# Pairwise feature products in 64-column matmuls, with the next tile turned first

## The chip, the cores and the metric

The kernel runs on one core of one Trainium2 chip. The metric is the device time of one execution in microseconds (us), as the median of several runs. All arithmetic and all data are float32.

## The reference

The input `sparse` has 16384 samples of 26 features of 128 numbers each; `dense` has 16384 x 128. For every sample the kernel forms the 325 products of two different features and puts three things side by side in a row of the output:

```
emb = sparse_features.reshape(B, 26, 128)
gram = jnp.einsum('bfd,bgd->bfg', emb, emb)
interactions = gram[:, _IU, _JU]          # pairs f < g, 325 of them
return jnp.concatenate([sparse_features, interactions, dense_features], axis=1)
```

An output row has 3328 + 325 + 128 = 3781 numbers. Every input number is copied to the output, so far more bytes than sums are needed.

## The kernel before

The batch is cut into 128 tiles of 128 samples, one sample to a partition. `row_buf` holds 12 tiles (slots) in SBUF, each with room for the 3328 sparse numbers and the 325 products of a sample. A load writes the sparse part of a slot from DRAM, and a store writes the whole slot (sparse and products, 3653 numbers per row) to the output; the dense part goes from DRAM to DRAM in a transfer of its own. The loops run over groups of 12 tiles, with the 12 slots of a group written out in the code of SP, VectorE (DVE), ScalarE (ACT) and GpSimd (POOL).

- **SP** issues twelve loads at the start. Then, for each tile in order, it waits until the tile is packed and issues its store (L108), and after it the load of the tile seven further on (L104, `AHEAD` = 7), which waits until the tile that was in that slot has been stored (L103). Both kinds share one queue. The first five tiles have no load behind their store, so the thirteenth load follows the sixth store.
- **TensorE (PE)** turns the features: `turn` makes 26 transposes of 128x128 (L141), in eight chunks of three or four, each into one of four PSUM banks. `products` (L146 to L155) then does, for a quad of four samples (32 quads to a tile, the four i of each), one matmul per sample: the sample's 32 columns of features are the stationary operand and 25 of them are streamed. The four samples of a quad lie in four column groups of the array. The trace has 256 matmul records and 256 weight loads for the 128 matmuls of a tile, and 26 of each for a turn. The order of PE is turn(0), then for every tile: products(t), turn(t+1). The loop over tiles is a real loop; the twelve variants of turn, one for each slot, stand behind one another in its body, and branches (L167, L170) choose one.
- **ACT and DVE** copy the turned chunks out of PSUM into `emb_t`, where the samples of a quad stand side by side (L216, L185). ACT has five of the eight chunks and DVE three. There is one `emb_t`, so products(t) must end before the copies of tile t+1, and products(t) waits for all copies of tile t (L148).
- **DVE** turns the products of a tile in blocks of 32x32 from PSUM to `gram_rows`, so that a sample has its products in its own partition: one instruction on 128 partitions (L191). `gram_rows` has two buffers.
- **POOL** packs: 25 small copies from `gram_rows` into the slot (L243), after which the store may go, and it issues the dense transfer of the tile (L245).

## Time and profile before

| | before |
|---|---|
| median of 3 runs (lowest to highest) | 1168.26 us (1167.65 to 1170.12) |
| the profiled execution's own time | 1167.95 us |
| its span, first to last instruction | 1166.4 us |
| mean granted TensorE clock | 0.926 of 2.4 GHz |
| busy share of the span | PE 65%, PE weight loads 62%, DVE 31%, ACT 29%, POOL 43% |
| moved by the DMA engines | 466.44 MB, mean 400 GB/s |

The DMA share is the mean over the sixteen DMA engines of the core. An engine of the core that is idle has a releaser in the rows, the event that ended its wait. SPq is SP's sequencer: an SPq row of DMA_DIRECT2D is the issue of a transfer, and a long one is an issue that could not be finished at once. "issue" in the chain of waits is time in which the engine waited for nothing that the profile shows. The quiet time around the span is 1167.95 - 1166.4 = 1.55 us.

### The profile page before, as it was taken

The page shows a single profiled execution, that of the slowest core. Times are in us where ns is not written, and L with a number is a line of the kernel's source. Part 1 is how long each engine was busy: PE and PEld are TensorE (multiplying, and loading weights), DVE is VectorE, ACT ScalarE, POOL GpSimd, SP SyncE. Part 2 cuts the span into 40 slices and gives each one's busy share as a digit, 9 for nine tenths or more (in the row PEclk, how much of TensorE's full clock was granted, in tenths as well). Part 3 has the DMA queues.
Part 4 walks back from the last instruction along what each step waited for, and adds up shares of the span by engine and source line. Part 5 has one row for each costly group of instructions (what it writes and reads, how often), then busy time and mean ns, then how long its engine had stood idle before and what let it go on. Part 6 is the DMA issues. An engine that isn't in the chain of part 4 may idle for free.

```text
span 1166.4 us, 81616 instructions
## 1 busy us (share of the span) xinstructions
PE 763.7 (65%) x36096; PEld 723.1 (62%) x36096; DVE 366.6 (31%) x513; ACT 343.6 (29%) x641; POOL 498.8 (43%) x3334
## 2 busy tenths in 40 slices
PE   4477777667666676666666766766666666666670
PEld 4466676656665666566656666666666666665660
DVE  1133333333323332323232333323333233323330
ACT  2133333323322332233223322322233223322330
POOL 1255555444444444444444434444454344444441
PEclk8799999998999989999999999989999899999996
DMA  9989999999999999999999999999999999999953
GB/s 388 419 334 409 415 420 418 425 425 422 422 419 422 425 420 424 423 424 420 423 420 412 410 401 408 404 402 410 413 405 397 410 401 412 402 405 402 405 230 148
DMA packets 41018, 466.44 MB, mean 400 GB/s; under 512 B 6144, under 2 KB 6144, under 8 KB 8192
## 3 DMA queue, kind: packets, MB, share of 16 engines
q1 hardware_dynamic: 36864, 457.52, 94.9%
q0 software_dynamic: 4096, 8.40, 2.0%
q14 instruction: 53, 0.43, 0.1%
q8 instruction: 5, 0.08, 0.0%
HBM read 226.49 MB, written 247.79 MB: 407 GB/s over the span
## 4 chain that ended last, share of the span: by engine, by line
DMA 55%; PE 16%; SPq 14%; issue 5%; POOL 4%; ACT 2%; DVE 1%; POOLq 0%; DVEq 0%
DMA row_buf<-sparse_dram 55%; SPq L108 11%; PE turned_ps L141 9%; PE gram_ps L154 7%; POOL row_buf L243 4%; SPq L104 3%; ACT emb_t L216 2%; DVE gram_rows L191 1%; POOL out_dram L245 0%; SPq L107 0%; POOLq L245 0%; POOLq L240 0%; POOLq L53 0%; SPq L103 0%; DVEq L189 0%
## 5 line engine op out<-in xcount | busy, mean ns | idle before, releaser
L243 POOL COPY row_buf<-gram_rows 128x25 f32<-128x25 f32 (+24 forms) x3200 | 438.9, 194 | 641.8 <-DVE gram_rows L191 641.8
L141 PE MATMUL turned_ps<-ident,row_buf 128*128 128x128 f32 x3328 | 456.2, 302 | 221.4 <-DMA row_buf<-sparse_dram 196.4
L216 ACT COPY emb_t<-turned_ps 128x384 f32<-128x384 f32 (+1 forms) x640 | 342.3, 552 | 791.9 <-PE turned_ps L141 782.8
L141 PEld LDWEIGHTS turned_ps<-ident,row_buf 128*128 128x128 f32 x3328 | 425.9, 157 | 234.2 <-issue 234.2
L154 PEld LDWEIGHTS gram_ps<-emb_t 128*32 128x32 f32 x32768 | 297.3, 109 | 182.0 <-issue 181.8
L154 PE MATMUL gram_ps<-emb_t 128*32 128x25 f32 x32768 | 307.5, 192 | 154.2 <-ACT emb_t L216 134.8
L185 DVE COPY emb_t<-turned_ps 128x384 f32<-128x384 f32 (+1 forms) x384 | 235.7, 635 | 331.1 <-PE turned_ps L141 319.2
L191 DVE STREAM_TRANSPOSE gram_rows<-gram_ps 128x800 f32<-128x800 f32 x128 | 130.2, 1017 | 441.2 <-PE gram_ps L154 441.2
L245 POOL DMA_DIRECT2D out_dram<-dense_dram x128 | 67.2, 525 | 2.0 <-issue 2.0
L216 ACT ACT_TABLE_LOAD x1 | 1.3, 1283 | 1.1 <-PEq L262 1.1
L202 DVE MEMSET emb_t<- 128x768 f32 x1 | 0.7, 698 | 1.5 <-PEq L262 1.5
L236 POOL TENSOR_SCALAR_AFFINE_SELECT ident<-ident 128x128 f32<-128x128 f32 x1 | 0.3, 290 | 1.1 <-DVE emb_t L202 1.1
L234 POOL MEMSET ident<- 128x128 f32 x1 | 0.2, 205 | 0.4 <-POOLq L262 0.4
L262 POOL MEMSET const-float32-0.0<- 128x1 f32 x1 | 0.1, 99 | 0.5 <-issue 0.5
L262 POOL MEMSET const-bfloat16-1.0<- 128x1 bf16 x1 | 0.1, 102 | 0.0
L262 POOL MEMSET const-uint8-127<- 128x1 uint8 x1 | 0.1, 102 | 0.0
L262 POOL MEMSET const-float32-1.0<- 128x1 f32 x1 | 0.1, 99 | 0.0
## 6 DMA issues: line engine op xcount, KB each, us to landing
out_dram<-row_buf SPq DMA_DIRECT2D x128, 1826.5 KB, 45.5
row_buf<-sparse_dram SPq DMA_DIRECT2D x128, 1664.0 KB, 45.6
out_dram<-dense_dram POOLq DMA_DIRECT2D x128, 64.0 KB
```

Source lines behind the costliest of these rows:

```text
L104: sp.dma_start(row_buf[:, u, 0:sparse_w], sparse_t[g * SLOTS + u]).then_inc(loaded[u], 16)
L108: sp.dma_start(out_t[g * SLOTS + u][:, 0:row_w], row_buf[:, u, :]).then_inc(stored[u], 16)
L141: last = nc.tensor.transpose(at, row_buf[:, u, f * D:(f + 1) * D], ident[:, :])
L154: last = nc.tensor.matmul(at, emb_t[:, q, i, :], emb_t[:, q, i, 0:NL], start=True, stop=True)
L185: nc.vector.tensor_copy(dst, src).then_inc(gathered[c % TBANKS], 1)
L191: nc.vector.transpose(gram_rows[u % 2][:, :, :], src).then_inc(gram_read, 1)
L202: nc.vector.memset(emb_t[:, :, :, NF:], 0.0).then_inc(zeroed, 1)
L216: nc.scalar.copy(dst, src).then_inc(gathered[c % TBANKS], 1)
L236: nc.gpsimd.affine_select(out=ident[:], in_=ident[:], compare_op=ALU.not_equal, fill=1.0, base=0, pattern=[[-1, P]], channel_multiplier=1) ...
L243: last = nc.gpsimd.tensor_copy(row_buf[:, u, at:at + NL - f], gram_rows[u % 2][:, f, f + 1:NF])
L245: pool.dma_start(out_t[g * SLOTS + u][:, row_w:], dense_t[g * SLOTS + u]).then_inc(dense_copied, 16)
L262: nc = bacc.Bacc("TRN2", target_bir_lowering=False, num_devices=1)
```

## The change

One matmul now takes two samples: 64 stationary columns (32 features of each of two samples) and 50 streamed columns (25 of each). Two samples' products with each other are computed too and not used. A tile has 64 matmuls in place of 128. The result of one tile fills four PSUM banks of 200 columns each, in place of two banks of 400 columns; in the partitions of sample i of a quad, only the columns of that same i are wanted. So the 32x32 turning on DVE becomes four instructions of 32 partitions each, and each picks its sample's columns.

`emb_t` becomes two buffers, by the parity of the tile, and the order of PE becomes turn(0), then for every tile: turn(t+1), products(t). To make room, `gram_rows` becomes one buffer: the turning of tile t waits until tile t-1 is packed. DVE does its copies of tile t+1 ahead of the turning of tile t, and one of its three chunks goes to ACT (ACT six, DVE two). The body of PE's loop now holds two tiles, with six variants of turn ahead of each of its two copies of products.

```
-    HALVES = 2
-    PER_BANK = QUAD // HALVES
-    ACT_CHUNKS = (0, 1, 3, 5, 7)
-    DVE_CHUNKS = (2, 4, 6)
+    PAIR = 2
+    GBANKS = 4
+    PER_BANK = QUAD // GBANKS
+    ACT_CHUNKS = (0, 1, 2, 3, 5, 7)
+    DVE_CHUNKS = (4, 6)
...
-        emb_t = sb("emb_t", [P, QUAD, NQUAD, QUAD])
-        gram_rows = [sb(f"gram_rows{i}", [P, NL, QUAD]) for i in range(2)]
+        emb_t = [sb(f"emb_t{i}", [P, QUAD, NQUAD, QUAD]) for i in range(2)]
+        gram_rows = sb("gram_rows", [P, NL, QUAD])
...
-            def products(tile):
+            def products(tile, odd):
                 for k in range(TBANKS):
                     pe.wait_ge(gathered[k], START + (tile + 1) * USES)
                 pe.wait_ge(gram_read, START + tile)
-                for h in range(HALVES):
-                    for j in range(PER_BANK):
-                        q = h * PER_BANK + j
-                        for i in range(NQUAD):
-                            at = gram_ps[i * QUAD:(i + 1) * QUAD, h, j * NL:(j + 1) * NL]
-                            last = nc.tensor.matmul(at, emb_t[:, q, i, :], emb_t[:, q, i, 0:NL], start=True, stop=True)
-                    last.then_inc(gram_done, 1)
+                n = PAIR * NL
+                for q in range(QUAD):
+                    j = q % PER_BANK
+                    for i in range(0, NQUAD, PAIR):
+                        at = gram_ps[i * QUAD:(i + PAIR) * QUAD, q // PER_BANK, j * n:(j + 1) * n]
+                        last = nc.tensor.matmul(at, emb_t[odd][:, q, i:i + PAIR, :].rearrange("d i f -> d (i f)"),
+                                                emb_t[odd][:, q, i:i + PAIR, 0:NL], start=True, stop=True)
+                last.then_inc(gram_done, 1)
...
             def turn_blocks(g, u):
-                dve.wait_ge(gram_done, (g * SLOTS + u + 1) * HALVES)
-                dve.wait_ge(packed[u % 2], START + earlier(g, u))
-                src = gram_ps[:, :, 0:PER_BANK * NL].rearrange("g h (q f) -> g f h q", q=PER_BANK)
-                nc.vector.transpose(gram_rows[u % 2][:, :, :], src).then_inc(gram_read, 1)
+                dve.wait_ge(gram_done, g * SLOTS + u + 1)
+                dve.wait_ge(packed, START + g * SLOTS + u)
+                products = gram_ps[:, :, 0:PER_BANK * PAIR * NL].rearrange(
+                    "g h (q i f) -> g i f h q", q=PER_BANK, i=PAIR)
+                for i in range(NQUAD):
+                    part = slice(i * QUAD, (i + 1) * QUAD)
+                    last = nc.vector.transpose(gram_rows[part, :, :], products[part, i % PAIR])
+                last.then_inc(gram_read, 1)
 
             def group(g, n, last):
                 for u in range(n):
-                    turn_blocks(g, u)
                     if not (last and u == n - 1):
                         gather(g, u + 1)
+                    turn_blocks(g, u)
```

The loop of PE after the change (the diff's new lines, cut):

```
+                    with pe.Fori(0, COUPLES) as s:
+                        couple = b * COUPLES + s
+                        with pe.If(g * (SLOTS // 2) + couple < tiles // 2):
+                            for odd in range(2):
+                                for hi in range(per_group):
+                                    with pe.If(b == hi):
+                                        for lo in range(COUPLES):
+                                            u = 2 * (hi * COUPLES + lo) + odd + 1
+                                            with pe.If(s == lo):
...
+                                                    turn(g, u)
...
+                                products(g * SLOTS + couple * 2 + odd, odd)
```

SP's program and the packing copies of POOL keep their order; `packed` becomes one semaphore.

## Rows read from the trace of the kernel before

**Rows 1.** The page, part 3: DMA queues, packets, MB, share of sixteen engines.
```profile
q1 hardware_dynamic: 36864, 457.52, 94.9%
q8 instruction: 5, 0.08, 0.0%
```

**Rows 2.** Waits over the span: waiter, releaser; total us, times, longest.
```profile
PE turned_ps L141 <- DMA row_buf<-sparse_dram: 196.4, 102, 7.8
```

**Rows 3.** Chain that ended last: start us, us, what; three store issues, 32 and 40 apart.
```profile
300.99 6.80 SPq L108
...
587.88 6.52 SPq L108
...
946.54 7.11 SPq L108
```

**Rows 4.** Windows of two stretches: us, busy per engine (x), clock, DMA share, GB/s.
```profile
218.30:576.20 357.90, 240.41 (x11280) 227.64 (x11280) 114.39 (x160) 106.94 (x200) 155.46 (x1040) 0.93 1.01 422
576.20:971.40 395.20, 266.62 (x12408) 252.63 (x12408) 125.97 (x177) 117.69 (x220) 171.27 (x1146) 0.93 1.00 408
```

**Rows 5.** Windows of the end, columns as in rows 4.
```profile
1140.00:1150.00 10.00, 0.00 (x0) 0.00 (x0) 0.45 (x1) 0.00 (x0) 3.89 (x26) 0.73 0.70 286
1150.00:1160.00 10.00, 0.00 (x0) 0.00 (x0) 0.00 (x0) 0.00 (x0) 0.00 (x0) 0.50 0.06 26
```

**Rows 6.** Line 104: its transfers from issue to landing.
```profile
DMA to landing us min/median/max: 6.7/45.6/48.5
```

**Rows 7.** Timeline of one tile: start us, us, engine, line, operation [idle, releaser].
```profile
612.43 3.06 PE L141 MATMUL turned_ps<-ident,row_buf 128*128 128x128 f32 x26 [2.20 <-DMA row_buf<-sparse_dram]
616.48 2.37 PE L154 MATMUL gram_ps<-emb_t 128*32 128x25 f32 x256 [0.99 <-ACT emb_t L216]
618.89 1.02 DVE L191 STREAM_TRANSPOSE gram_rows<-gram_ps 128x800 f32<-128x800 f32 x1 [3.14 <-PE gram_ps L154]
620.09 3.42 POOL L243 COPY row_buf<-gram_rows 128x25 f32<-128x25 f32 x25 [4.64 <-DVE gram_rows L191]
623.67 6.53 SPq L108 DMA_DIRECT2D out_dram<-row_buf  x1
```

**Rows 8.** Windows of the start, columns as in rows 4.
```profile
50.00:60.00 10.00, 7.10 (x471) 6.70 (x458) 3.87 (x5) 2.66 (x5) 3.89 (x26) 1.00 1.01 414
60.00:70.00 10.00, 8.13 (x307) 7.82 (x308) 4.10 (x6) 4.55 (x9) 5.75 (x40) 1.00 0.95 387
70.00:80.00 10.00, 6.99 (x433) 6.47 (x433) 3.44 (x6) 3.45 (x7) 5.93 (x40) 1.00 0.59 237
```

**Rows 9.** Timeline of the start, columns as in rows 7.
```profile
45.23 3.42 POOL L243 COPY row_buf<-gram_rows 128x25 f32<-128x25 f32 x25 [18.34 <-DVE gram_rows L191]
75.27 3.43 POOL L243 COPY row_buf<-gram_rows 128x25 f32<-128x25 f32 x25 [3.23 <-DVE gram_rows L191]
79.10 0.44 SPq L104 DMA_DIRECT2D row_buf<-sparse_dram  x1
```

**Rows 10.** Chain of waits in the start: start us, us, what.
```profile
15.28 5.14 issue
...
26.92 13.42 issue
```

**Rows 11.** Windows of two single products, columns as in rows 4.
```profile
40.34:43.97 3.63, 3.62 (x256) 3.51 (x256) 0.00 (x0) 0.00 (x0) 0.00 (x0) 0.50 1.02 426
56.42:58.82 2.40, 2.40 (x256) 2.29 (x256) 0.00 (x0) 0.00 (x0) 0.40 (x1) 1.00 1.05 432
```

**Rows 12.** Groups kept apart by shape: busy us, mean ns | idle before.
```profile
L216 ACT COPY emb_t<-turned_ps 128x384 f32<-128x384 f32 x512 | 278.0, 543 | 98.3 <-PE turned_ps L141 89.2
L185 DVE COPY emb_t<-turned_ps 128x384 f32<-128x384 f32 x256 | 150.1, 586 | 285.5 <-PE turned_ps L141 285.4
```

**Rows 13.** Timeline of the last tile, columns as in rows 7.
```profile
1133.00 3.05 PE L141 MATMUL turned_ps<-ident,row_buf 128*128 128x128 f32 x26 [1.03 <-DMA row_buf<-sparse_dram]
1140.62 3.42 POOL L243 COPY row_buf<-gram_rows 128x25 f32<-128x25 f32 x25 [3.54 <-DVE gram_rows L191]
```

More of the change, by code:

```diff
@@ L13 @@
 AHEAD = 7
-QUARTET = 4
+COUPLES = 2
 BANK = 512
@@ L32, in interactions_kernel @@
     assert out.shape[1] == row_w + dense_w and NF <= QUAD
-    assert rest % QUARTET == 0 and SLOTS % QUARTET == 0 and 0 < rest and AHEAD <= SLOTS
+    assert rest % 2 == 0 and SLOTS % (2 * COUPLES) == 0 and 0 < rest and AHEAD <= SLOTS
     first_pair = [f * NL - f * (f - 1) // 2 for f in range(NL)]
@@ L40, in interactions_kernel @@
     USES = CHUNKS // TBANKS
-    HALVES = 2
-    PER_BANK = QUAD // HALVES
-    ACT_CHUNKS = (0, 1, 3, 5, 7)
-    DVE_CHUNKS = (2, 4, 6)
-    assert max(n for _, n in chunks) * P <= BANK and PER_BANK * NL <= BANK
+    PAIR = 2
[3 more added lines that the diff above has]
+    DVE_CHUNKS = (4, 6)
+    assert max(n for _, n in chunks) * P <= BANK and PER_BANK * PAIR * NL <= BANK
     sparse_t = sparse.rearrange("(t p) n -> t p n", p=P)
@@ L161, in _ @@
                 with pe.Fori(0, per_group) as b:
-                    with pe.If(g * per_group + b < tiles // QUARTET):
-                        with pe.Fori(0, QUARTET) as s:
-                            products(g * SLOTS + b * QUARTET + s)
-                            for hi in range(per_group):
-                                with pe.If(b == hi):
-                                    for lo in range(QUARTET):
-                                        u = hi * QUARTET + lo + 1
-                                        with pe.If(s == lo):
-                                            if lo < QUARTET - 1:
-                                                turn(g, u)
-                                            else:
-                                                with pe.If(g * per_group + b < tiles // QUARTET - 1):
-                                                    turn(g + u // SLOTS, u % SLOTS)
+                    with pe.Fori(0, COUPLES) as s:
[7 more added lines that the diff above has]
+                                            with pe.If(s == lo):
+                                                if not odd:
+                                                    turn(g, u)
+                                                else:
+                                                    with pe.If(g * (SLOTS // 2) + couple < tiles // 2 - 1):
+                                                        turn(g + u // SLOTS, u % SLOTS)
+                                products(g * SLOTS + couple * 2 + odd, odd)
         @block.vector
@@ L201, in _ @@
                 dve.sem_inc(gathered[2 * i], START)
-            nc.vector.memset(emb_t[:, :, :, NF:], 0.0).then_inc(zeroed, 1)
-            dve.wait_ge(zeroed, 1)
+            for i in range(2):
+                nc.vector.memset(emb_t[i][:, :, :, NF:], 0.0).then_inc(zeroed, 1)
+            dve.wait_ge(zeroed, 3)
             gather(0, 0)
@@ L231, in _ @@
         def _(pool):
-            for i in range(2):
-                pool.sem_inc(packed[i], START)
+            pool.sem_inc(packed, START)
             nc.gpsimd.memset(ident[:], 0.0).then_inc(zeroed, 1)
-            pool.wait_ge(zeroed, 2)
+            pool.wait_ge(zeroed, 3)
             nc.gpsimd.affine_select(out=ident[:], in_=ident[:], compare_op=ALU.not_equal, fill=1.0,
@@ L242, in pack @@
                     at = sparse_w + first_pair[f]
-                    last = nc.gpsimd.tensor_copy(row_buf[:, u, at:at + NL - f], gram_rows[u % 2][:, f, f + 1:NF])
-                last.then_inc(packed[u % 2], 1)
+                    last = nc.gpsimd.tensor_copy(row_buf[:, u, at:at + NL - f], gram_rows[:, f, f + 1:NF])
+                last.then_inc(packed, 1)
                 pool.dma_start(out_t[g * SLOTS + u][:, row_w:], dense_t[g * SLOTS + u]).then_inc(dense_copied, 16)
```

18 lines of the change are left out of this document (8 added, 10 removed).

## The prediction

> **What bounds the kernel now.** I read the views in this order: the DMA queues, who waited for whom, the chain that ended last, windows over the middle, the end and the start, and the timeline where they pointed.
>
> The queue of loads and stores keeps the sixteen DMA engines busy for 94.9% of the span [rows 1]. TensorE waits 196.4 us for loads, on 102 of the 128 tiles [rows 2], so from some point on it runs at the pace at which data arrive. That pace is read from the chain: three store issues, 32 and 40 tiles apart, give (587.88 - 300.99) / 32 = 8.965 us and (946.54 - 587.88) / 40 = 8.967 us a tile [rows 3]. It doesn't change, though the bytes moved fall from 422 to 408 GB/s between two stretches that lie nearly the same way [rows 4]. A pace that stands still while the mean rate falls belongs to something else than the mean. The end shows what: from 1150 to 1160 us the share of the DMA engines is 0.06, and one of sixteen is 0.0625 [rows 5]. One DMA engine is late with its part of every transfer, the others run ahead of it until they have nothing left to do, and a load has landed only when the late one has landed its part. I read the 8.97 us a tile as the time of that engine.
>
> Between issue and landing a load takes 45.6 us in the median, but 6.7 at best [rows 6], so most of it is standing in the queue. In the middle of the run a tile goes from landed to packed in 11.1 us: its turn starts at 612.43 and its packing ends at 620.09 + 3.42 = 623.51 [rows 7]. Then the store is issued and with it the load seven tiles on. That is a loop of seven tiles, 7 x 8.97 = 62.8 us: 45.6 in the queue, 11.1 in the engines, and some 6 in SP, whose issue is held up (6.53 us in rows 7).
>
> The only other stretch in which DMA is not full is the start. From 60 to 80 us its share is 0.95 and 0.59, so (0.05 + 0.41) x 10 = 4.6 us are idle in the mean over the engines [rows 8]. The twelve first loads are in, and the engines set the pace: the packing of tiles 1 and 5 starts at 45.23 and 75.27 [rows 9], (75.27 - 45.23) / 4 = 7.51 us a tile, for a store that DMA moves in about half of 8.97. The thirteenth load goes out at 79.10, behind tile 5's packing and store, and from there on DMA stays full. Tile 1 is that late because TensorE stood still for 5.14 and 13.42 us with nothing to wait for [rows 10]. The five instruction packets of queue 8, 0.08 MB [rows 1], fit its code being brought in beside the first loads; there are only five, so the loop of TensorE isn't fetched again later.
>
> **The change part by part.** The working goes from the profiled execution, 1167.95 us, span 1166.4 and 1.55 around it. It lies 0.31 us under the median of 1168.26.
>
> *Products.* 256 passes (of a weight load and a matmul) become 128, of twice the weights and twice the streamed columns, in two column groups where there were four. No row has this shape. Below: if a pass costs its issue alone, half the passes take half of 2.37 us [rows 7], 1.2 us. Above: two groups in place of four, each with twice the work per pass and half the passes, 2 x 2.37 = 4.74 us. In between lie the rows of two clocks: 3.63 us at 0.50 and 2.40 at 1.00 [rows 11]. At half clock a group of four passes takes 3.63 / 64 = 56.7 ns, 68 cycles of 1.2 GHz, for 32 + 25 = 57 columns in each of the four groups side by side, 11 more than its columns. With 64 + 50 = 114 columns that is 125 cycles, 52 ns at full clock, and 64 x 52 ns = 3.3 us. I take 3.3, nearest to those rows: TensorE loses 0.9 us a tile by the wide products and no longer waits for the copies of the same tile, 0.99 us in rows 7. Its cycle is 3.06 (turn) + 3.3 + about 1.4 of branches and waits = 7.8 us, under 8.97: hidden by the loads, with 1.2 us of cover. At 4.74 it is 9.2 and the cover is gone.
>
 By it the products take the upper end, 4.74 us, and the third rival below happens; by the clock rows they take 3.3.
>
> *Turning of the products.* One DVE instruction of 1.02 us on 128 partitions [rows 7] becomes four on 32, with 800 elements in each partition as before. What 32 partitions cost no row shows: 4 x 0.25 = 1.0 below, if time went by the data, 4 x 1.02 = 4.1 above, if by the elements of a partition. I take 4.1: DVE then works 4.1 + two chunks (1.3) = 5.4 us a tile. One chunk of 0.59 us goes to ACT, whose sixth chunk makes 6 x 0.54 = 3.3 us [rows 12]. Both stay under 8.97.
>
> *One `gram_rows`.* The turning waits for the packing of the tile before, and the packing for the turning: 4.1 + 0.18 + 3.42 + about 0.1 = 7.8 us a tile, from rows 7. Behind the waiting turning on DVE stand the two copies of the next tile, for which TensorE's banks 0 and 2 wait; the chain still fits into 8.97. So products, turning and packing all cost nothing in the middle.
>
> *The next tile first.* products(t) now stand behind the landing and the turn of tile t+1. From landed to packed takes 8.97 + 3.06 + 0.5 + 3.3 + 4.1 + 0.2 + 3.4 = 23.5 us in place of 11.1. The loop of seven tiles stays 62.8 us as long as the late DMA engine has work: 62.8 - 23.5 = 39.3 us are left for queue and transfer, where 6.7 are needed for a load alone and about 9 for the load and the store ahead of it. The queue gets shorter and SP is held up less; the late engine doesn't run dry. Cost 0. If that engine's pace depended on the depth of the queue, the sign would be open.
>
> *The start.* Six variants of turn, of 52 instructions or more, now lie ahead of the first products, and six ahead of the second, so code comes in another order, at the rate of rows 10. The loop is about as long as before, and its end, behind products(1), was reached at 40.3 us, when the second stall ended. products(1) now lie ahead of that end and can finish soon after it, about 40.5; before they only started there and ended at 43.97 [rows 11]. Then turning (4.1) and packing (3.6) end at 48.2, where they ended at 48.65 [rows 9]. Four more tiles at 7.8 bring tile 5 to 79.4 against 78.7: +0.7 us, and the thirteenth load is that much later. Below: with no stall at all, tile 5 is packed ten us sooner and the gap of 4.6 us in rows 8 is closed, but not more. Above: one more wait for code, 13.42 / 2 = 6.7 us by rows 10.
>
> *The end.* The last load lands at 1133.00 and its tile is packed at 1144.04 [rows 13]. Now turn(127), products(126), turning and packing of 126 and then of 127 follow: 3.1 + 0.5 + 3.3 + 4.2 + 3.6 + 7.8 = 22.5, packed at 1155.5. The late DMA engine has seven stores left at 1133, so it comes to the last one at about 1166.4 - 33.4 / 7 = 1161.6. Cost 0, with about 6 us of cover; up to +3 if clock or turning is slower.
>
> Sum: 1167.95 + 0.7 (start) + 0 (middle) + 0 (end) = **1168.7 us**, 0.4 over the median shown, which is no change. A measurement of this kernel can tell about 0.2% (2.3 us) from none.
>
> **The rivals.**
> - *The start closes up.* Code in the new order arrives in time, the gap of rows 8 goes: 1167.95 - 4.6 = 1163.4 us. For it: the second stall of 13.42 us falls on a jump to the end of the loop, and the new order puts useful work (a turn and products) ahead of it. Against it: the new chain of turning and packing is slower than 7.51, and the late engine's own gap may be less than the mean.
> - *The start opens.* One more wait for code: 1167.95 + 6.7 = 1174.7. For it: products(0) now lie behind six variants. It decides as soon as tile 5 is packed after 80 us.
> - *TensorE becomes the bound* (slower). Products of 4.74 us make its cycle 3.06 + 4.74 + 1.4 = 9.2; 0.23 us over 8.97 on some 115 tiles is 26 us: 1194. It decides from products of 4.5 us up. Against it: the rows of two clocks. Clock dips add to it: the mean is 0.93 [rows 4].
> - *The landing is a latency, not a queue.* If a load needs its 45.6 us whatever the depth, seven tiles take 45.6 + 23.5 = 69.1 us, 9.9 a tile: 0.9 x 115 = 104, 1272. Against it: 6.7 us at best [rows 6].
> - *Code is fetched again on each tile.* A stall of 5.14 us [rows 10] on each tile makes TensorE's cycle 12.9, 3.9 x 126 = 490, 1660. Against it: five packets in a whole run full of jumps [rows 1]. The Trainium skill (Runtime: NRT & Kernel Launch, Instruction fetch mechanics) says that a taken branch to outside the two pages held forces a fetch; the trace of before doesn't agree, with its five packets.
>
> **How the numbers follow.** Forecast 0.47 (its own range 1166 to 1172); start closes up 0.23; start opens 0.15; TensorE bound 0.08; latency 0.05; fetch 0.02. Range: 1163 to 1176 holds the first three and leaves out 0.15. Faster (under 1165.9): most of the second case and a little of the first, 0.25. Within 0.2%: 0.42, from the first and a rest of the second and third. Slower: 0.33, the last four and the upper edge of the first.
>
> **What would show it right or wrong.** Right: store issues 8.97 us apart in the middle, TensorE still waiting for loads on most tiles, SP's issues short, one DMA engine alone at the end, the thirteenth load at 78 to 81 us. The size of the products (3.3), of the turning (4 x 1.02) and of the packing chain (7.8) stand in the timeline. Wrong: another pace in the middle, in either direction, would mean that the late DMA engine isn't a fixed bound; an idle of TensorE named "issue" after 60 us would mean code; DVE or POOL waiting while no load is missed would mean the chain.

## The result, and the profile after

The changed kernel takes **1205.13 us** (median of 4 runs, 1201.48 to 1207.42), the kernel before 1168.03 on the same chip: a ratio of 1.0311, 95% interval 1.0282 to 1.034. That is 37.1 us slower, and 29 us over the upper end of the range. The profiled execution has a span of 1205.8 us, where it had 1166.4.

Parts 2, 3 and 5 of the page after, with the rows that answer to [rows 1, 12]; in part 2 one figure is a fortieth of the span, 30 us:

```profile
GB/s 389 421 272 416 421 422 422 422 425 423 421 421 423 426 422 424 423 413 391 392 374 394 378 374 380 380 377 371 390 376 393 383 376 370 395 371 392 374 231 205
...
q1 hardware_dynamic: 36864, 457.52, 93.3%
...
q8 instruction: 5, 0.08, 0.0%
...
L196 DVE STREAM_TRANSPOSE gram_rows<-gram_ps 32x800 f32<-32x800 f32 x512 | 518.4, 1013 | 476.6 <-PE gram_ps L151 471.4
...
L151 PE MATMUL gram_ps<-emb_t 128*64 128x50 f32 x16384 | 511.1, 222 | 56.0 <-DVE gram_rows L196 18.3
```

Same packets, same bytes, same five packets of code in queue 8. From the 5th to the 17th slice it moves 421 to 426 GB/s; from the 19th to the 38th 370 to 395. So the loss lies in the second half, and it is one of DMA.

Windows of both kernels: stretch, its length, busy us of PE, PEld, DVE, ACT and POOL with their instructions, granted clock, DMA share, GB/s. After:

```profile
60.00:70.00 10.00, 9.49 (x177) 8.86 (x175) 6.48 (x8) 4.75 (x11) 3.89 (x26) 1.00 0.81 326
70.00:80.00 10.00, 7.94 (x163) 7.06 (x161) 6.96 (x9) 3.48 (x9) 4.01 (x27) 1.00 0.59 242
80.00:90.00 10.00, 8.97 (x218) 8.41 (x219) 6.11 (x8) 3.31 (x7) 5.60 (x40) 1.00 0.68 251
...
218.30:520.00 301.70, 250.75 (x5345) 232.26 (x5347) 182.43 (x210) 101.81 (x210) 135.38 (x907) 0.99 1.01 423
560.00:1100.00 540.00, 418.98 (x8650) 390.39 (x8650) 298.11 (x341) 169.29 (x341) 218.82 (x1462) 0.97 0.97 382
...
0.00:530.00 530.00, 432.67 (x9102) 400.94 (x9104) 306.42 (x354) 175.74 (x361) 226.57 (x1514) 0.99 0.99 411
0.00:900.00 900.00, 720.16 (x14990) 668.99 (x14990) 511.55 (x588) 292.19 (x595) 376.16 (x2515) 0.98 0.98 399
```

Before:

```profile
0.00:530.00 530.00, 352.71 (x16856) 333.78 (x16858) 171.20 (x240) 161.58 (x301) 230.35 (x1540) 0.94 1.00 414
0.00:900.00 900.00, 601.17 (x28491) 569.08 (x28492) 289.53 (x405) 271.55 (x507) 391.05 (x2615) 0.94 1.00 412
```

ACT counts tiles: five copies a tile before, six after. By 530 us both have turned 60.2 tiles (301 / 5 and 361 / 6). By 900 us it is 101.4 against 99.2: 2.2 tiles, 20 us, are lost in between, and the rest of the 37 us is lost after 900. The starts of the turns say the same more sharply. The turn of tile 60 (counted from 0), in the timeline before and after (columns as in rows 7):

```profile
532.43 3.06 PE L141 MATMUL turned_ps<-ident,row_buf 128*128 128x128 f32 x26 [1.70 <-DMA row_buf<-sparse_dram]
...
532.48 4.72 PE L138 MATMUL turned_ps<-ident,row_buf 128*128 128x128 f32 x26 [2.00 <-DMA row_buf<-sparse_dram]
```

Up to here nothing is lost. The turn of the last tile starts at 1133.00 before and at 1171.58 after.

The chain of waits after (start us, us, what):

```profile
17.85 4.04 issue
...
332.10 3.95 PE gram_ps L151 x128
340.31 3.96 PE gram_ps L151 x128
348.61 3.95 PE gram_ps L151 x128
...
595.44 41.44 DMA row_buf<-sparse_dram
652.58 42.05 DMA row_buf<-sparse_dram
```

Up to some 365 us the chain is the engines, TensorE first, tile after tile, (348.61 - 332.10) / 2 = 8.26 us each. Most of that is one loop: products (3.94 us), the turning of these products on VectorE (4.09), and only then the next products, as there is one PSUM place for them. After that the chain is mostly transfers: a load is issued at 595.44, lands 41.44 us later, and 57.14 us after its issue the next load of the chain goes out.

The waits after (waiter, releaser: us, times, longest) and the line of the loads, as in [rows 2, 6]:

```profile
PE turned_ps L138 <- DMA row_buf<-sparse_dram: 163.3, 88, 7.9
```

```profile
DMA to landing us min/median/max: 6.8/39.5/42.6
```

The timeline after (start us, us, engine, line, operation [idle before, releaser]), with the start, one tile, the first and last of the 44 store issues between 640 and 1060 us, two more from between them, and the last tile; it answers to [rows 3, 7, 9, 13]:

```profile
46.50 3.42 POOL L249 COPY row_buf<-gram_rows 128x25 f32<-128x25 f32 x25 [10.37 <-DVE gram_rows L196]
79.88 3.43 POOL L249 COPY row_buf<-gram_rows 128x25 f32<-128x25 f32 x25 [4.32 <-DVE gram_rows L196]
83.71 0.43 SPq L101 DMA_DIRECT2D row_buf<-sparse_dram  x1
...
598.41 3.23 PE L138 MATMUL turned_ps<-ident,row_buf 128*128 128x128 f32 x26 [1.69 <-DMA row_buf<-sparse_dram]
607.76 4.72 PE L138 MATMUL turned_ps<-ident,row_buf 128*128 128x128 f32 x26 [2.03 <-DMA row_buf<-sparse_dram]
612.41 3.94 PE L151 MATMUL gram_ps<-emb_t 128*64 128x50 f32 x128
616.40 4.09 DVE L196 STREAM_TRANSPOSE gram_rows<-gram_ps 32x800 f32<-32x800 f32 x4 [3.65 <-PE gram_ps L151]
617.78 3.23 PE L138 MATMUL turned_ps<-ident,row_buf 128*128 128x128 f32 x26 [1.43 <-DMA row_buf<-sparse_dram]
620.66 3.43 POOL L249 COPY row_buf<-gram_rows 128x25 f32<-128x25 f32 x25 [6.73 <-DVE gram_rows L196]
624.25 0.34 SPq L105 DMA_DIRECT2D out_dram<-row_buf  x1
624.79 0.35 SPq L101 DMA_DIRECT2D row_buf<-sparse_dram  x1
...
642.24 0.34 SPq L105 DMA_DIRECT2D out_dram<-row_buf  x1
...
703.77 3.24 PE L138 MATMUL turned_ps<-ident,row_buf 128*128 128x128 f32 x26 [1.40 <-DMA row_buf<-sparse_dram]
710.27 0.34 SPq L105 DMA_DIRECT2D out_dram<-row_buf  x1
...
1055.24 0.33 SPq L105 DMA_DIRECT2D out_dram<-row_buf  x1
...
1171.58 3.24 PE L138 MATMUL turned_ps<-ident,row_buf 128*128 128x128 f32 x26 [1.53 <-DMA row_buf<-sparse_dram]
1193.87 3.42 POOL L249 COPY row_buf<-gram_rows 128x25 f32<-128x25 f32 x25 [6.78 <-DVE gram_rows L196]
```

The pace is read from the store issues: (1055.24 - 642.24) / 43 = **9.60 us a tile**. The same reading of the kernel before gives (1054.22 - 642.46) / 46 = 8.95. Some 60 tiles at 0.65 more are 39 us: the pace of the second half is about the whole loss. Two more things are to be seen. SP is no longer held up: its store issue takes 0.34 us, where it took 6.53 [rows 7]. And its two issues, a store and a load some 0.5 us behind it, now come together at much the same distance from a landing: a turn that waited for its load starts at 617.78, and the next store goes out 6.47 us later (624.25); at 703.77 and 710.27 it is 6.50 us. Over the 44 such turns between 640 and 1060 us it is 5.97 in the median, 5.2 to 6.8.

### The profile page after: what moved, and what is told of

Its sections match the earlier page's. It is cut to its first block, busy times and chain, and to the rows that moved or that the text cites. A ratio compares the mean times of both kernels' runs of the same rounds, so it can differ in the third digit from the quotient of the medians.

```text
span 1205.8 us, 48754 instructions
## 1 busy us (share of the span) xinstructions
PE 944.3 (78%) x19712; PEld 878.1 (73%) x19712; DVE 672.0 (56%) x770; ACT 378.3 (31%) x769; POOL 499.1 (41%) x3334
## 4 chain that ended last, share of the span: by engine, by line
DMA 47%; PE 30%; DVE 9%; issue 7%; POOL 4%; SPq 1%; ACT 0%; DVEq 0%; POOLq 0%
DMA row_buf<-sparse_dram 47%; PE gram_ps L151 20%; PE turned_ps L138 10%; DVE gram_rows L196 9%; POOL row_buf L249 4%; ACT emb_t L223 0%; DVE emb_t L185 0%; SPq L105 0%; DVEq L54 0%; SPq L101 0%; POOL out_dram L251 0%; POOLq L251 0%; POOLq L246 0%; POOLq L54 0%; DVEq L183 0%
## 5 line engine op out<-in xcount | busy, mean ns | idle before, releaser
L196 DVE STREAM_TRANSPOSE gram_rows<-gram_ps 32x800 f32<-32x800 f32 x512 | 518.4, 1013 | 476.6 <-PE gram_ps L151 471.4
L223 ACT COPY emb_t<-turned_ps 128x384 f32<-128x384 f32 (+1 forms) x768 | 377.1, 577 | 796.0 <-PE turned_ps L138 794.9
L138 PE MATMUL turned_ps<-ident,row_buf 128*128 128x128 f32 x3328 | 435.0, 288 | 189.3 <-DMA row_buf<-sparse_dram 163.3
L151 PEld LDWEIGHTS gram_ps<-emb_t 128*64 128x64 f32 x16384 | 497.8, 139 | 81.9 <-issue 61.2
L151 PE MATMUL gram_ps<-emb_t 128*64 128x50 f32 x16384 | 511.1, 222 | 56.0 <-DVE gram_rows L196 18.3
L138 PEld LDWEIGHTS turned_ps<-ident,row_buf 128*128 128x128 f32 x3328 | 380.3, 147 | 229.4 <-issue 203.6
L185 DVE COPY emb_t<-turned_ps 128x512 f32<-128x512 f32 (+1 forms) x256 | 152.2, 637 | 43.5 <-PE turned_ps L138 40.1
L251 POOL DMA_DIRECT2D out_dram<-dense_dram x128 | 67.2, 525 | 2.0 <-issue 2.0
## 6 DMA issues: line engine op xcount, KB each, us to landing
row_buf<-sparse_dram SPq DMA_DIRECT2D x128, 1664.0 KB, 39.5
```

Source lines behind the costliest of these rows:

```text
L138: last = nc.tensor.transpose(at, row_buf[:, u, f * D:(f + 1) * D], ident[:, :])
L151: last = nc.tensor.matmul(at, emb_t[odd][:, q, i:i + PAIR, :].rearrange("d i f -> d (i f)"), emb_t[odd][:, q, i:i + PAIR, 0:NL], start=Tru ...
L185: nc.vector.tensor_copy(dst, src).then_inc(gathered[c % TBANKS], 1)
L196: last = nc.vector.transpose(gram_rows[part, :, :], products[part, i % PAIR])
L223: nc.scalar.copy(dst, src).then_inc(gathered[c % TBANKS], 1)
L251: pool.dma_start(out_t[g * SLOTS + u][:, row_w:], dense_t[g * SLOTS + u]).then_inc(dense_copied, 16)
```

## The experiments

All ratios are against the kernel before on the same chip (medians of 1167 to 1168 us). "Pace" is always read as above, from the first and last of SP's store issues between 640 and 1060 us and their number. "Moment" is the time from the start of a turn that waited for its load to SP's next store issue, by the rows of the timeline, as the median over the turns of the same stretch (42 to 47 of them; most lie within 1 us of it, but in one_late_plus_4 and later_by_3 some lie anywhere in the cycle). One table first; "13th load" is the time of its issue. The last three columns are read from one profiled execution of each kernel. Its own time can lie off the median: 1212.35 us in one_turn_later, 1200.08 in one_late_plus_4, 1186.64 in later_by_3.

| kernel | us | ratio, 95% interval | pace | moment | 13th load |
|---|---|---|---|---|---|
| before | 1168.0 | 1 | 8.95 | 3.31, SP held up | 79.10 |
| changed | 1205.13 | 1.0282 to 1.034 | 9.60 | 5.97 | 83.71 |
| store_late | 1176.8 | 1.0049 to 1.0101 | 9.11 | 2.62 | 77.90 |
| store_two_late | 1177.21 | 1.0052 to 1.0102 | 9.01 | 2.73 | 78.35 |
| before_ahead6 | 1175.65 | 1.0045 to 1.0088 | 9.12 | 2.73 | 85.94 |
| dense_on_sp | 1186.68 | 1.0154 to 1.0188 | 9.10 | no one place | 79.15 |
| one_late_plus_4 | 1193.72 | 1.0186 to 1.0236 | 9.41 | 7.08 | 84.25 |
| eight_ahead | 1168.34 | 0.9992 to 1.0016 | 8.99 | store 6.21, load 5.04 | 75.53 |
| one_turning | 1167.2 | 0.9988 to 1.0007 | 9.01 | 3.21 | 80.31 |
| two_turnings | 1184.11 | 1.0106 to 1.0171 | 9.19 | 4.16 | 81.44 |
| one_turn_later | 1203.36 | 1.0287 to 1.0331 | 9.71 | 6.21 | 82.16 |
| later_by_3 | 1190.62 | 1.0178 to 1.0228 | 9.24 | 0.40 | 86.52 |
| issue_next_turned | 1175.54 | 1.0049 to 1.0091 | 9.00 | 2.72 | 88.12 |
| issue_next_packed | 1224.26 | 1.0469 to 1.0513 | 9.47 | 6.02 | 92.57 |
| load_alone_held | 1174.85 | 1.0049 to 1.0096 | 9.02 | store 6.34, load 2.81 | 87.27 |
| store_alone_held | 1175.92 | 1.004 to 1.0089 | 9.08 | load 6.31, store 2.63 | 84.27 |

### The two parts of the change alone

**next_turn_first**: the new order and the second `emb_t`, with the old products.

```
 the changed kernel, but
-    for i in range(0, NQUAD, PAIR):        # 64 columns
+    for i in range(NQUAD):                 # 32 columns, 256 passes
...
-    for i in range(NQUAD):                 # four turnings of 32 partitions
-        last = nc.vector.transpose(gram_rows[part, :, :], products[part, i % PAIR])
+    last = nc.vector.transpose(gram_rows[:, :, :], src)
```

> The changed order alone: turn(t+1) ahead of products(t), two buffers of turned features, one gram_rows, six chunks on ACT; the products are again 32 columns for one sample, turned by one DVE instruction of 128 partitions. Theory Depth (the later products lengthen the time from landed to store by a tile, the loop of seven tiles leaves less for the queue, and the late DMA engine goes slower with a shallow queue): from landed to issue about 20 us, between 11 of before and 26 of the changed kernel, pace 9.2 to 9.4 us a tile once TensorE waits for loads, total 1180 to 1200. Theory Engines (the wide products and the four turnings slow the tile or disturb the transfers): pace 8.97, total 1165 to 1172.

Measured: 1924.38 us, ratio 1.6437 to 1.6508. Part 3 of its page, and a line of its waits:

```profile
q8 instruction: 288, 4.72, 1.1%
...
PE turned_ps L138 <- issue: 525.1, 138, 15.7
```

288 packets of code in place of five: the loop now holds two copies of products with twice the passes. TensorE stands 525.1 us ahead of its turns with nothing to wait for that the profile shows. This is the stall that the prediction named as its last rival, in a kernel with a longer loop (TensorE's mean granted clock also fell, to 0.70), and it hides what the order alone does. The test says nothing about the change's own loss, whose page shows five packets.

**wide_alone**: 64 columns and four turnings, in the old order (on VectorE too, which turns before it copies).

```
 the changed kernel, but
-    for odd in range(2):  turn(next tile);  products(tile, odd)
+    for odd in range(2):  products(tile, odd);  turn(next tile)
```

> The wide products alone: 64 columns for two samples and four turnings of 32 partitions as in the changed kernel, but products(t) ahead of turn(t+1) as before, and DVE turns before it copies. Theory Depth: from landed to issue 15 to 17 us, the queue keeps over 40 us of the seven tiles, pace 8.97 to 9.1, total 1168 to 1182. Theory Engines: 1200 or more, as the changed kernel (1205).

Measured: 1311.53 us, ratio 1.1199 to 1.1263. Its waits:

```profile
PE gram_ps L151 <- DVE emb_t L184: 264.8, 126, 2.4
```

TensorE stands 2.1 us on each tile for the copies of the same tile, waits for a load only once, and the pace is 9.97 us a tile: with wide products in the old order the engines are the bound. The new order takes 106 us off that. So what each part of the change costs alone these two runs don't show.

### Is it the depth of the queue?

Theory A: the changed kernel issues later after a landing, so fewer transfers stand in the queue, and the late DMA engine goes slower for it. **store_late** and **store_two_late** put the delay alone on the kernel before: SP stores tile t, and loads the seventh after it, when tile t+1 (or t+2) is packed, from the thirteenth tile on.

```
 the kernel before, but
-            def store(g, u):
-                sp.wait_ge(packed[u % 2], START + earlier(g, u) + 1)
+            def store(g, u, late):
+                n = u + late                   # late: 1, or 2 in store_two_late
+                sp.wait_ge(packed[n % 2], START + earlier(g, n) + 1)
```

> The kernel before with nothing changed on TensorE, DVE, ACT or POOL: from the thirteenth tile on SP issues the store of tile t (and with it the load of tile t+7) only when tile t+1 is packed. Theory Depth: some 9 us of delay alone, 20 us from landed to issue, make it as slow as the changed order alone, 1180 to 1200, and SP's issues are short. Theory Engines: unchanged, 1166 to 1172.

> The kernel before, SP issuing the store of tile t and the load of tile t+7 only when tile t+2 is packed (from the thirteenth tile on). From landed to issue about 11 + 18 = 29 us, a little more than the 27 us of the changed kernel, with TensorE, DVE, ACT and POOL as before. Theory Depth (delay alone makes the loss): pace 9.5 to 9.7 us a tile in the second half, total 1198 to 1220. Rival (the delay costs little, as the 9 us of one tile late did with 0.75%, and the wide products or the four turnings cost the rest): twice the loss of one tile late, 1182 to 1190.

Measured: 1176.8 and 1177.21. A whole tile of delay costs 0.75%, a second one costs nothing. The changed kernel's delay is shorter than two tiles and costs 3.1%. Less depth alone doesn't do it.

**before_ahead6** and **eight_ahead** change the depth itself (`AHEAD` 7 to 6 in the kernel before, 7 to 8 in the changed one).

> The kernel before with loads six tiles ahead in place of seven: the loop of a load has six tiles, 6 x 8.97 = 53.8 us, of which 11.1 are spent from landed to packed; 42.7 are left, between the 45.6 of before and the 39.5 of the changed kernel. Theory Depth: 1168 to 1180, about as one tile late (41.3 us, 1177). Rival (only the sum of loads and stores in flight counts, which the twelve slots fix): 1166 to 1170.

> The changed kernel with loads eight tiles ahead in place of seven, so that eight tiles share the loop of a load and four the store. Theory Depth: 8 tiles x pace = queue + 27 us; with 39.5 us of queue the loop alone would allow 8.4 us a tile, so the pace returns to about 9.0 unless the wait for the stored slot (four tiles, 36 us, against 35 us from issue to landing) takes its place; total 1170 to 1195. Theory Engines: no change, 1201 to 1209.

Measured: 1175.65 and 1168.34. One tile less costs the old kernel as much as one tile of delay. One tile more gives the changed kernel all of its loss back. Its SP now waits for something else; SP's own waits:

```profile
SPq L105 <- POOL row_buf L249: 484.2, 128, 20.8
SPq L101 <- DMA out_dram<-row_buf: 473.5, 78, 7.6
```

The load of tile t+8 goes out when a store has landed (473.5 us of waiting on 78 tiles), no longer right behind a store. So this run changed the depth and the moment of the issues together, and doesn't tell the two apart.

**dense_on_sp** lets SP issue the dense transfers (the line moved from POOL to behind SP's load), to see whether the one DMA engine is late because of POOL's queue.

> The kernel before with the dense transfers issued by SP behind each tile's load, and none by POOL. The Trainium skill (DMA: Bandwidth & Descriptors, Latency and other measured facts) names two DMA engines that are usually slower and suspects the descriptor rings of transfers issued by GpSimd. If that makes the late DMA engine late, the pace drops from 8.97 towards the 8.55 of the first half's mean rate (422 GB/s) and the total to 1110 to 1140; if the lateness has another cause, 1165 to 1172, or some us more by SP's third issue a tile.

Measured: 1186.68, pace 9.10. The pace didn't get better, so the lateness isn't cured; moving these transfers costs 19 us, and why stays open.

### Is it the time on VectorE?

**one_turning** replaces the changed kernel's four turnings by one on 128 partitions, 3.1 us less a tile (1.02 in place of 4.09); **two_turnings** by two on 64, 2.05 us less. Both leave out the picking of each sample's own columns, so part of their output isn't the reference's.

```
 the changed kernel, but (one_turning)
-                for i in range(NQUAD):
-                    part = slice(i * QUAD, (i + 1) * QUAD)
-                    last = nc.vector.transpose(gram_rows[part, :, :], products[part, i % PAIR])
+                last = nc.vector.transpose(gram_rows[:, :, :], products[:, 0])
```

> The changed kernel with one turning of 128 partitions in place of the four of 32: DVE works 3.1 us less a tile. It takes sample 0's columns of each pair for all partitions, so the products of every second sample in the output are wrong. Theory Depth: from landed to issue 3.1 us less, the loop of seven tiles gives 3.1 / 7 = 0.44 us a tile back on the 67 tiles of the part that waits for loads, 30 us: 1173 to 1182. Rival (the delay of a whole tile by the order is what counts, the 3 us do not): 1195 or more.

> The changed kernel with two turnings of 64 partitions in place of four of 32, so some 2.0 us less on VectorE from products to packing (every second half of the samples then has wrong products). One turning, 3.1 us less, took 1167.2, four take 1205. A, depth: the loss shrinks with the delay, 38 us x 1.05/3.1 above 1167, about 1180. B, the moment: on one side or the other, 1167 to 1172 or 1195 to 1205. C, slack: about 1180, as A.

Measured: 1167.2 and 1184.11. The turning, which was counted as hidden, decides: 3.1 us less of it a tile give the whole loss of 38 us back, 0.6 us a tile. But the cut does two things: VectorE gets slack (theory C: the engines have too little of it to make good a late landing), and SP's issues come earlier after the landing (theory B: the moment matters).

**one_turn_later** parts these two: one turning, so VectorE keeps its slack, and SP held back by 24 small copies on POOL, so that the moment is again that of the changed kernel.

```
 one_turning, and (in pack, behind the dense transfer's issue)
+                for x in range(24):
+                    held = nc.gpsimd.tensor_copy(spare[:, x, :], ident[:, 0:8])
+                held.then_inc(ready, 1)
 and in SP's store
-                sp.wait_ge(packed, START + g * SLOTS + u + 1)
+                sp.wait_ge(ready, START + g * SLOTS + u + 1)
```

> The changed kernel with one turning of 128 partitions (1167.2 alone; every second sample's products are then wrong), and SP held back by 24 small copies on GpSimd (about 3 us) so that its issues follow the landings by as much as in the changed kernel, while VectorE keeps the 3.1 us it gained. A, depth: 1200 to 1210, the loop is as long as the changed kernel's. B, the moment: 1195 to 1210, the issue is back in the bad moment. C, the slack of the engines: 1165 to 1175.

Measured: 1203.36, pace 9.71. The whole loss is back, though TensorE, VectorE and ScalarE have the same work as in one_turning; only POOL has the 24 copies more. Theory C falls. A and B stand.

### Depth or moment?

**later_by_3** delays SP in the same way in the changed kernel itself (20 copies), which only makes the queue shallower.

> The changed kernel, SP told to store a tile and load the seventh after it only when GpSimd has also done 20 small copies after the tile's packing and its dense transfer's issue (about 2.5 to 3 us at the 137 ns of a packing copy); nothing else is later, the copies go to a buffer that nobody reads. Theory A, the queue is too shallow: the loop from a tile's load to its slot's reuse loses 3 us more, so at least as much again as one step of the change cost, 1225 to 1245 us. Theory B, the issue is tied to a landing and falls at a bad moment of the slowest DMA engine's work: 3 us moves it out of that moment, to either side of it, and the time falls, 1167 to 1185. Theory C, the engines of the changed kernel have too little slack to make good a late landing: the delay is not on their path, 1200 to 1225.

Measured: 1190.62, **14.5 us faster than the changed kernel**. A falls: a longer delay made it faster. B has the sign, though its range ended at 1185. **one_late_plus_4** adds such a delay (32 copies) to store_late.

> The kernel before (32 columns, one turning, its order), SP told to store tile t and load the seventh after it only when tile t+1 is packed and GpSimd has also done 32 small copies (about 4 to 4.5 us); that makes the load follow the landing of t+1 by some 15.5 us, the changed kernel's distance, with the engines of the kernel before. The same without the copies took 1176.8, with a whole tile more 1177.21. A, the queue is too shallow: between those two, 1176 to 1179, if depth alone counts. B, the moment counts: about 1200, as the changed kernel. C, the engines' slack: 1175 to 1180.

Measured: 1193.72, where 9 us of delay gave 1176.8 and 18 us gave 1177.21. About half a tile between them is worse than either: what counts comes round with the tile.

**issue_next_turned** and **issue_next_packed** carry the delay of the changed kernel on, to about 5.5 us and to a whole tile.

```
 the changed kernel, but (issue_next_packed with packed in place of gram_read)
-                sp.wait_ge(packed, START + g * SLOTS + u + 1)
+                sp.wait_ge(gram_read, START + g * SLOTS + u + 2)
```

> The changed kernel, SP storing tile t and loading tile t+7 when VectorE has turned the products of tile t+1, in place of when tile t is packed: about 5.5 us later (a tile's 9.0 less the packing's 3.43). Delays of 0 and about 2.6 us gave 1205 and 1190.6. Theory A, depth: over 1215. Theory B, the moment against the slowest engine's cycle of some 9 us: as one_turning, which is 3.1 us earlier (5.5 and 3.1 add up to almost one cycle), 1168 to 1180. Theory D, later is better because fewer transfers are in flight: 1175 to 1190.

> The changed kernel, SP storing tile t and loading tile t+7 when tile t+1 is packed, a whole tile (about 9 us) later, so that its issues fall into the same place of the cycle as in the changed kernel. A, depth: over 1240. B, the moment: the changed kernel's time again, 1195 to 1215. D, later is better: below issue_next_turned, 1167 to 1180.

Measured: 1175.54 and 1224.26. Issued 5.5 us *later*, the changed kernel loses 30 us of its 37; issued a whole tile later, it has them back and 19 us more. A third theory, D (later is better, as less is in flight), falls with the second run; A falls with the first. B gave both signs, but 1224 lies 9 us over its range. Rows of the two timelines, a turn that waited and SP's next store. issue_next_turned:

```profile
807.36 3.25 PE L141 MATMUL turned_ps<-ident,row_buf 128*128 128x128 f32 x26 [1.39 <-DMA row_buf<-sparse_dram]
810.26 0.34 SPq L108 DMA_DIRECT2D out_dram<-row_buf  x1
```

issue_next_packed:

```profile
92.57 0.43 SPq L101 DMA_DIRECT2D row_buf<-sparse_dram  x1
...
804.88 4.63 PE L141 MATMUL turned_ps<-ident,row_buf 128*128 128x128 f32 x26 [1.95 <-DMA row_buf<-sparse_dram]
810.82 0.33 SPq L108 DMA_DIRECT2D out_dram<-row_buf  x1
```

With the issues 2.72 us after the landing in the median the pace is 9.00; with them 6.02 after it is 9.47, the changed kernel's pace nearly (9.60 at 5.97). So the pace of the slow kernel is there again. The 19 us on top lie earlier: the thirteenth load goes out at 92.57, 8.9 us behind the changed kernel's 83.71, and the turn of tile 60 starts at 548.1 in place of 532.5.

**load_alone_held** and **store_alone_held** move one issue of the pair by about 5.5 us and leave the other where it was.

```
 the changed kernel, but (load_alone_held)
                     store(g, u)
+                        sp.wait_ge(gram_read, START + g * SLOTS + u + 2)
                         load(g, u + AHEAD)
 (store_alone_held: the load first, and the store behind it with that wait)
```

> The changed kernel, the store issued when its tile is packed as there, and only the load of the seventh tile after it held back until the next tile's products are turned (about 5.5 us). With both issues there the time was 1175.5. If it is the load's moment that counts: 1168 to 1180. If it is the store's: 1195 to 1215. Depth alone: over 1215, since the loads' loop is 5.5 us longer.

> The changed kernel, the load of tile t+7 issued first, when tile t is packed, and the store of tile t behind it, held back until the next tile's products are turned (about 5.5 us). If the load's moment counts: 1195 to 1210. If the store's: 1168 to 1180. Depth alone: as the changed kernel or a little faster, 1180 to 1205.

Measured: 1174.85 and 1175.92. Both expected one of the two to stay slow, and neither did. load_alone_held's timeline:

```profile
801.18 0.34 SPq L106 DMA_DIRECT2D out_dram<-row_buf  x1
803.82 3.24 PE L141 MATMUL turned_ps<-ident,row_buf 128*128 128x128 f32 x26 [1.39 <-DMA row_buf<-sparse_dram]
806.83 0.35 SPq L102 DMA_DIRECT2D row_buf<-sparse_dram  x1
810.33 0.34 SPq L106 DMA_DIRECT2D out_dram<-row_buf  x1
```

The store still comes 6.51 us after the landing here (6.34 in the median) and doesn't bring the slow pace; in store_alone_held the load comes at 6.31 and doesn't either. What costs is the pair of them at that moment.

What the DMA engines do at that moment is seen in the trace's DMA view of a short stretch: share of the sixteen engines in tenths, in 40 slices of 0.525 us. The changed kernel from 699 to 720 us (pairs issued at 700.51, 710.27 and 719.17):

```profile
DMA  9994399999999939999999557999999909998999
```

load_alone_held from 800 to 821 us:

```profile
DMA  9899999998999999999999999997998999999999
```

In the changed kernel the share falls to 4 and 3 tenths in the two slices from 700.6 on, and to 5, 5 and 7 in the three from 710.5 on, both times right behind the pair's issue: most engines have nothing left just as SP hands them two transfers at once. With the pair split there is no such hole. The row books a packet in the slice where it starts, and a packet takes about a slice, so a single low figure (the 3 at 706.9, the 0 at 715.8) need not be a pause; by the packets' own times there are two, 0.21 of the engines busy from 701.1 to 701.6 and 0.44 from 711.1 to 711.6. Over 640 to 1060 us, the stretch of the pace, the share is 0.97 in the changed kernel and in issue_next_packed, 0.96 in one_late_plus_4, 0.95 in one_turn_later and 0.98 in later_by_3, and 1.00 in one_turning, issue_next_turned, load_alone_held and store_alone_held. That says less than it seems: each tile has the same bytes, so a slower pace leaves the quick engines idle whatever makes it slow.

The trace has more on the late engine itself. Each transfer is shared out to the sixteen engines, and each of them leaves a landing mark when its part is done. Between 640 and 1060 us of the changed kernel the sixteenth mark of a transfer comes 18.8 us (median) behind the fifteenth, and 30.7 behind the eighth. The sixteenth mark of the transfer ahead always comes at least 30 us after a transfer's issue, so the late engine always has work. The time from one sixteenth mark to the next is then its own time for a transfer (means):

| kernel | its part of a load, us | of a store | together |
|---|---|---|---|
| before | 4.28 | 4.70 | 8.98 |
| changed, 220 to 520 us | 3.99 | 5.07 | 9.06 |
| changed, 640 to 1060 us | 4.56 | 5.03 | 9.58 |
| one_turn_later | 4.96 | 4.78 | 9.74 |
| issue_next_turned | 3.95 | 5.05 | 9.00 |
| load_alone_held | 3.93 | 5.08 | 9.02 |

So the pace is the late engine's own time, and in the second half of the changed kernel, where the turns wait for landings, its part of the loads takes longer. The holes don't lengthen the loads they fall into: of its 44 loads, the 16 that meet at least 0.2 us with fewer than half of the engines at work take 4.44 us, the other 28 take 4.63.

**What is shown and what is open.** Shown: the loss is a slower pace of the late engine, which has work all the time; with seven loads ahead, this pace depends on where in the tile's cycle the pair of issues falls, in both kernels and whatever the engines' slack. In the table a pair at 2.6 to 3.2 us goes with paces of 9.0 to 9.1, a pair at 6.0 to 6.2 with 9.5 to 9.7, and those between and beyond (4.16, 0.40, 7.08) with 9.2 to 9.4. The moment alone is not a rule: eight_ahead, with its load at 5.04 us, its store at 6.21 and one tile more in the queue, runs at 8.99. Open: why the late engine's part of a load takes some 0.6 us longer when the pair comes at that moment. The holes go with the slow pace in the changed kernel, but that they make it is not shown, and the figures by load speak against it.

## Why the prediction was wrong, point by point

- **What bounds the kernel.** One late DMA engine that the others wait for: the landing marks bear it out (8.98 us a tile before), and show a second one that lags. In the kernel before the fifteenth mark comes 17.5 us and the sixteenth 34.2 behind the eighth. But "a pace that stands still" was taken for a fixed time of that engine. In the sixteen kernels of the table, which all move the same bytes, the pace runs from 8.95 to 9.71.
- **Products**, predicted 3.3 us, measured 3.94, between the bounds of 1.2 and 4.74. The working from the rows of two clocks mis-sized it by 0.64 us. The engines' cycle came to 8.26 in place of 7.8, and not as TensorE's busy time alone: products and turning follow each other, 3.94 + 4.09 of it, a loop that the prediction didn't add up. It stayed under the loads' pace, so this step alone cost nothing; the cover was 0.7 and not 1.2.
- **Turning**, predicted 4 x 1.02, measured 4.09 us (1013 ns each): right. What it was said to cost, nothing, was wrong: 3.1 us less of it a tile are worth 38 us in all (one_turning). In the second half it isn't on the path as an engine's time (one_turn_later has the short turning and the loss); it sets when SP issues.
- **Packing chain**, predicted 7.8. From the turning's start at 616.40 to the packing's end at 620.66 + 3.43 it is 7.69, under the pace, as said.
- **The next tile first**: this is the step that failed. Its sizes were about right: from landed to packed 23.5 was predicted, and 598.41 to 624.09 is 25.7 us, of which 9.35 is the space to the next landing. For queue and transfer 39.3 us were to be left, and a load took 39.5 in the median; that this fits so well is luck, as the loop had become 7 x 9.60 = 67.2 us and not 62.8. That the late engine doesn't run dry was right too: 30 us of work stood ahead of it at the least. What failed is the conclusion "Cost 0", that an engine with work keeps its pace: it took 9.58 us a tile in place of 8.98. From the turn of tile 60 to that of the last tile the changed kernel takes 38.5 us more, nearly the whole loss. With SP no longer held up, its two issues came together some 6 us after each landing, and at that place the pace is slow: with the pair 5.5 us later, or one of the two 5.5 us later, it is 9.0 to 9.1 again. The sentence that the sign is open if the pace depended on the queue named the place, but not the mechanism, and it got no price and no chance.
- **The start**, predicted +0.7. The second stall became short: 4.04 us and two smaller ones. But tile 1 was packed 1.3 us later than before (46.50 against 45.23), the tiles after it came at (79.88 - 46.50) / 4 = 8.35 us, the engines' cycle, in place of 7.8, and the thirteenth load went out at 83.71, 4.6 later. The DMA share from 60 to 90 us is 0.81, 0.59 and 0.68. It was made up: by the turn of tile 60 the changed kernel is 0.1 us behind the kernel before (532.5 and 532.4). So the term was too small by 4 us where it was read, the thirteenth load, and cost next to nothing.
- **The end**, predicted 0: last turn to last packing is 1171.58 to 1197.29, 25.7 us for the 22.5 predicted, and from that turn to the end of the span it is 34.2 us against 33.4 before. The cover held.
- **The rivals.** The start did open a little, by other means than a wait for code. TensorE didn't become the bound in the second half, where 88 turns wait for loads, but together with the turning of its products it was the bound in the first. The landing as a latency is wrong: 39.5 us and not 45.6. Code fetched on each tile didn't happen here, with five packets; next_turn_first shows that it was no idle thought. By the Trainium skill (Runtime: NRT & Kernel Launch, Instruction fetch mechanics) a taken branch to outside the window of two pages forces a fetch. The trace of the changed kernel, with its five packets, doesn't agree; that of next_turn_first, with its 288, can be read so.

## What to carry to other kernels

A step that comes later is not free because the loop it belongs to has time to spare: look at what the issuing engine will wait for afterwards. In the kernel before SP was held up at its issues (6.53 us at a store); in the changed one it is not (0.34 us), and its pair of issues came at one place of the cycle, some 6 us behind a landing, which nobody had chosen. And a bounding engine that always has work need not keep its pace: read its time from its landings before and after. Then try that place: issue the two transfers apart, later, or one tile further ahead. Of the versions tried, eight loads ahead is the one that makes this change harmless (1168.34, the same as before); none that gives the whole output beat the kernel before.

## What the runs showed of the hardware that was not expected

- A store and a load issued back to back cost 0.6 us a tile by their moment: the same two issues, 5.5 us later, took the pace from 9.60 to 9.00 and gave 30 us back.
- Two of the sixteen DMA engines lag in these streams. In the kernel before, between 640 and 1060 us, the first fourteen landing marks of a transfer lie within 3.4 us in the median, the fifteenth comes 17.5 and the sixteenth 34.2 us behind the eighth.
- A turning of 32x32 blocks costs by the elements of a partition: 1013 ns on 32 partitions, 1014 on 64 (two_turnings), 1.02 us on 128 [rows 7].
- Half the passes of twice the width were not cheaper: 128 of 64 + 50 columns in two column groups take 3.94 us, 256 of 32 + 25 in four took 2.37 [rows 7], both at a granted clock of 1.00.
- The same loop with 256 in place of 128 passes in each of its two copies of products had its code fetched in 288 packets in place of five, and took 1924 us.
